# A graph-attention kernel: the uniform product of each pass cut to two rows by 65 columns and moved behind the first tile, four tiles in place of two without a second mask, and minus V made by VectorE

### What is the reference?

```python
h = jnp.maximum(_layernorm(x, axis=-1), 0.0)
h = jnp.einsum('bnd,hde->bhne', nodes_embed, W)
mask = (node_adj == t + 1).astype(h.dtype)[:, None]
weight = weight + mask * (e_src[:, :, t, :, None] + e_dst[:, :, t, None, :])
weight = jax.nn.leaky_relu(weight, negative_slope=0.01)
weight = jnp.where(node_adj[:, None] == 0, NEG, weight)
attention = jax.nn.softmax(weight, axis=-1)
dst = jnp.einsum('bhij,bhje->bhie', attention, h) + bias[None, :, None, :]
out = jax.nn.relu(dst) + h
...
out = (out - mu) / jnp.sqrt(var + EPS) * ln_gamma[None, :, None, :] + ln_beta[None, :, None, :]
```

### What was edited?

The uniform product reads two rows (the two 16-bit parts of the sum) and writes only the first 65 columns of the V half; it comes after the first tile's product with `mask`, which now starts the sums, and no longer in front of the pass. Its buffer `lone` loses the cleared half, and with it the clearing and a wait of the loading queue. TensorE's waits stand on its products, where a semaphore instruction of its own behind each wait (`wait_apart`) took them before. `WHOLE_J` goes from 2 to 4: four tiles of each output tile take `mask` by minus V and `at` by V, and the first half of `other` is made for 4 tiles instead of 6. VectorE, at the end of the fourth pass of the head before, makes minus V (now 4 tiles, 128x520) in place of ScalarE (2 tiles, 128x260); the first one is made ahead of the first pass, and doesn't wait for `rows_out` as ScalarE's did.

```diff
-        eps_row = sb(keep, "eps_row", [1, P], BF16)
+        eps_row = sb(keep, "eps_row", [2, P], BF16)
...
-        lone = [sb(keep, f"lone{i}", [1, 2, 2, AUG], F16) for i in (0, 1)]
+        lone = [sb(keep, f"lone{i}", [2, AUG], F16) for i in (0, 1)]
...
-                for i in (0, 1):
-                    last = nc.gpsimd.memset(lone[i][:], 0.0)
-                last.then_inc(sums_clear, 1)
...
-                    sp.wait_ge(sums_clear, 1)
...
-    WHOLE_J = 2
+    WHOLE_J = 4
...
-                    sums = hsum_dram[bass.ds(b, 1), :].rearrange("o (l h e) -> o h l e", l=2, h=HEADS)
-                    sp.dma_start(lone[q][:, 1, :, :], sums[:, h, :, :]).then_inc(uv_loaded[q], 16)
+                    sums = hsum_dram[b:b + 1, :].rearrange("o (l h e) -> (o l) h e", l=2, h=HEADS)
+                    sp.dma_start(lone[q][:], sums[:, h, :]).then_inc(uv_loaded[q], 16)
...
-                def negate_v(n, q):
-
-                    act.wait_ge(uv_loaded[q], 32 * (n // 2 + 1) + 16 * START)
-                    nc.scalar.activation(minus_v[q][:], uv[q][:, 0:WHOLE_J, COLS:2 * COLS], ACT.Copy,
-                                         scale=-1.0).then_inc(minus_made, 1)
...
-                        if j == 14 and more:
-                            negate_v(n + 1, q)
...
                 act.wait_ge(rows_out, 1)
-                negate_v(0, 0)
...
                     if u == 0:
-                        wait_apart(pe, uv_loaded[q], 32 * (n // 2 + 1) + 16 * START, pe_passed)
-                        wait_apart(pe, minus_made, done(n), pe_passed)
-                    wait_apart(pe, evacuated, freed(p, 2), pe_passed)
+                        pe.wait_ge(uv_loaded[q], 32 * (n // 2 + 1) + 16 * START)
+                        pe.wait_ge(minus_made, done(n))
+                    pe.wait_ge(evacuated, freed(p, 2))
                     sums = m_ps[u % 2]
-                    for it in range(UNIT_TILES):
-                        nc.tensor.matmul(sums[:, it, 0:2 * COLS], eps_row[:],
-                                         lone[q][:].rearrange("o k l e -> o (k l e)"), start=True, stop=False)
                     for m in range(halves):
-                        wait_apart(pe, others_done, done(halves * p + m), pe_passed)
+                        pe.wait_ge(others_done, done(halves * p + m))
                         for it in range(UNIT_TILES):
                             for j in range(half_tiles * m, half_tiles * (m + 1)):
                                 nc.tensor.matmul(sums[:, it, 0:COLS], tile_of(mask[u % 2], j, it),
-                                                 uv[q][:, j, 0:COLS], start=False, stop=False)
+                                                 uv[q][:, j, 0:COLS], start=j == 0, stop=False)
                                 if j < WHOLE_J:
                                     nc.tensor.matmul(sums[:, it, COLS:2 * COLS], tile_of(mask[u % 2], j, it),
                                                      minus_v[q][:, j, :], start=False, stop=False)
+                                    if j == 0:
+                                        nc.tensor.matmul(sums[:, it, COLS:COLS + AUG], eps_row[:], lone[q][:],
+                                                         start=False, stop=False)
                                     nc.tensor.matmul(sums[:, it, COLS:2 * COLS], tile_of(at[u], j, it),
                                                      uv[q][:, j, COLS:2 * COLS], start=False, stop=False)
                                     continue
...
+                def negate_v(n, q):
+
+                    dve.wait_ge(uv_loaded[q], 32 * (n // 2 + 1) + 16 * START)
+                    nc.vector.tensor_scalar(minus_v[q][:], uv[q][:, 0:WHOLE_J, COLS:2 * COLS], -1.0, None,
+                                            ALU.mult).then_inc(minus_made, 1)
...
+                    if u == 3 and n < heads - 1:
+                        negate_v(n + 1, 1 - q)
...
                 dve.wait_ge(first_bits, 1)
+                negate_v(0, 0)
```

More of the change, by code:

```diff
@@ L322, in rows_block @@
         first_max_done = sem(s, "first_max_done")
-        passed, sums_clear = sem(s, "passed"), sem(s, "sums_clear")
+        passed = sem(s, "passed")
         def half_of(r, l):
@@ L432, in load_first @@
                     sp.dma_start(uv0[:].rearrange("p t c -> p (t c)"), uv_dram[0:P, :]).then_inc(uv_loaded[0], 16)
-                    sp.wait_ge(sums_clear, 1)
                     sp.wait_ge(sum_stored, 16 * (START + batches - 2))
-                    sums = hsum_dram[0:1, :].rearrange("o (l h e) -> o h l e", l=2, h=HEADS)
-                    sp.dma_start(lone[0][:, 1, :, :], sums[:, 0, :, :]).then_inc(uv_loaded[0], 16)
+                    sums = hsum_dram[0:1, :].rearrange("o (l h e) -> (o l) h e", l=2, h=HEADS)
+                    sp.dma_start(lone[0][:], sums[:, 0, :]).then_inc(uv_loaded[0], 16)
                 def store_sum(b):
@@ L833, in edges_block @@
         h_loaded, x_loaded, y_stored = sem(s, "h_loaded"), sem(s, "x_in_loaded"), sem(s, "y_stored")
-        passed, pe_passed = sem(s, "passed"), sem(s, "pe_passed")
+        passed = sem(s, "passed")
         neg_ready, rho_ready, rows_out = sem(s, "neg_ready"), sem(s, "rho_ready"), sem(s, "rows_out")
```

### What did one profiled run look like?

The page is one execution under the profiler, slowest core; times in us unless marked ns, Lnnn a source line. Parts: engine busy times, 40 slices in busy tenths (PEclk is TensorE's granted clock), DMA queues, the critical chain, the costliest instruction groups (busy, mean ns, idle before and its releaser), DMA issues. The chain is left out here.

```text
span 1551.6 us, 44187 instructions
## 1 busy us (share of the span) xinstructions
PE 1378.5 (89%) x18864; PEld 1221.9 (79%) x18864; DVE 1436.2 (93%) x2519; ACT 1301.6 (84%) x1231; POOL 170.4 (11%) x125
## 2 busy tenths in 40 slices
PE   4989889738699999999999999999999999999990
PEld 3544454438599999999999899999999999998990
DVE  3989788977599999999999999999999999999994
ACT  2878788669599999999999999999999999999910
POOL 0444455610000000000000000000000000000000
PEclk9999999959799999999999999999999999999995
DMA  7799989994949886967888699769886976955001
GB/s 153 194 303 285 277 283 312 313 266 112 121 86 202 209 250 123 210 190 215 166 166 238 151 199 194 244 113 192 219 248 127 212 192 193 183 142 197 30 2 55
DMA packets 219938, 293.44 MB, mean 189 GB/s; under 512 B 147384, under 2 KB 149824, under 8 KB 207168
## 3 DMA queue, kind: packets, MB, share of 16 engines
q1 hardware_dynamic: 215280, 242.39, 50.6%
q0 software_dynamic: 4464, 48.24, 25.8%
HBM read 284.58 MB, written 138.16 MB: 272 GB/s over the span
## 5 line engine op out<-in xcount | busy, mean ns | idle before, releaser
L1088 PE MATMUL m_ps<-uv,mask 128*128 128x130 f16 x8192 | 1053.9, 222 | 47.3 <-DVE other L1136 32.5
L1000 ACT ACTIVATE bits<-s_row,neg_now 128x2048 int8<-128x2048 f32 x502 | 972.8, 1996 | 8.0 <-DMA s_row<-score_cols 3.9
L1096 PE MATMUL m_ps<-uv,other 128*128 128x130 f16 x7168 | 910.6, 223 | 1.9 <-issue 1.9
L1088 PEld LDWEIGHTS m_ps<-uv,mask 128*128 128x128 fp8e4 x8192 | 815.1, 100 | 76.0 <-issue 76.0
L1096 PEld LDWEIGHTS m_ps<-uv,other 128*128 128x128 fp8e4 x7168 | 706.3, 99 | 3.0 <-issue 3.0
L1130 DVE TENSOR_TENSOR mask<-bits,at 128x1024 int32<-128x1024 int32 x256 | 311.4, 1217 | 0.3 <-ACTq L1057 0.2
L1136 DVE TENSOR_TENSOR other<-mask,at 128x768 int32<-128x768 int32 (+1 forms) x256 | 277.7, 1085 | 0.0
L1093 PE MATMUL m_ps<-uv,at 128*128 128x130 f16 x1024 | 206.9, 224 | 0.0
L1091 PE MATMUL m_ps<-minus_v,mask 128*128 128x130 f16 x1024 | 206.6, 223 | 0.0
L561 PE MATMUL h_ps<-wx,normed_t 128*128 128x296 f32 x512 | 150.4, 440 | 29.6 <-DVE score L653 29.6
L1152 DVE SCALAR_TENSOR_TENSOR v_part<-m_ps,rho_now,v_part 128x130 f32<-128x130 f32 x512 | 144.5, 345 | 31.8 <-ACT v_part L1011 31.8
(11 more groups left out here) (88 smaller groups left out, 1038.2 us busy)
## 6 DMA issues: line engine op xcount, KB each, us to landing
uv_rows<-tables SPq DMA_DIRECT2D x32, 1040.0 KB, 8.0
uv<-uv_rows SPq DMA_DIRECT2D x32, 1040.0 KB
edge_pairs<-adj_dram POOLq DMA_DIRECT2D x32, 1024.0 KB, 14.7
s_row<-score_cols SPq DMA_DIRECT2D x32, 1024.0 KB, 8.4
h_rows<-haug SPq DMA_DIRECT2D x8, 2080.0 KB
h_own<-h_rows SPq DMA_DIRECT2D x8, 2080.0 KB, 18.3
xt<-x_dram SPq DMA_DIRECT2D x8, 2048.0 KB, 10.0
out_dram<-y SPq DMA_DIRECT2D x8, 2048.0 KB, 7.5
```

Source lines behind the costliest of these rows:

```text
L1000: one = nc.scalar.activation(of_node(bits[q][:].bitcast(I8), j), s_row[q][:], ACT.Sign, scale=-1.0, bias=neg_now[q][:, j:j + 1])
L1088: nc.tensor.matmul(sums[:, it, 0:COLS], tile_of(mask[u % 2], j, it), uv[q][:, j, 0:COLS], start=False, stop=False)
L1096: last = nc.tensor.matmul(sums[:, it, COLS:2 * COLS], tile_of(other[u % 2], j, it), uv[q][:, j, COLS:2 * COLS], start=False, stop=j == til ...
```

### How fast was the old version?

| what | value |
|---|---|
| time, median of 3 | 1554.37 us (1551.43 to 1557.17) |
| time of the profiled execution | 1553.65 us |
| its span in the profile | 1551.6 us |
| PE busy, share of the span | 1378.5 us, 89% |
| DVE (VectorE) busy | 1436.2 us, 93% |
| ACT (ScalarE) busy | 1301.6 us, 84% |
| POOL (GpSimd) busy | 170.4 us, 11% |
| mean granted TensorE clock | 0.951 of full speed |

### What did the forecast say?

VectorE was taken as the limit, with TensorE nearly level after the change. Counting 13 of VectorE's net 21 us plus 4 us at the start gave 17 us less: 1537 us, between 1522 and 1553.

### Faster or slower?

The edit cost 4.7% of the run time.

The changed kernel takes 1629.38 us (median of 4, 1621.31 to 1633.10) beside 1555.10 us of the kernel before on the same chip (median of 4): a ratio of 1.0473, 95% interval 1.0426 to 1.0521. It is slower by about 74 us. The profiled execution took 1632.18 us, its span is 1630.3 us.

What follows compares the result with a forecast made beforehand.

Steps and rivals of the forecast that it cites:

- The limit before: Edges block: VectorE sets the pace, busy 199.08 of 200 us; TensorE has about 3% of room, about 33 us idle.
- VectorE's saving: First half of `other`: 34 us less in 128 passes; minus V adds 13 us; net about 21 us, 13 counted.
- TensorE's added products: Four tiles instead of two: 8 more products a pass, 1024 in all at 62 ns, about 64 us more.
- The uniform product: On TensorE: a quarter of the columns, no place ahead of the pass, takes away about half of 78.9 us.
- The way to the other side: Uniform product stays nearly as dear; TensorE gains 54 us against 33 us room, becomes limit: about 1575 us; slower 0.13.
- The start: Start of the edges block: TensorE waited 32.4 us for minus V, now made earlier; 4 us less counted.

### Why was the prediction wrong?

The prediction was 1537 us, faster; the measured time is 1629.38 us. The main cause: the uniform product, of two rows, now stands alone in each chain of products of 128 rows, and TensorE pays 226 ns for it four times in a pass; with the 8 more products of each pass that makes TensorE, which had some room, the limit. With nothing else changed than zeros that pad this product to 128 rows, the kernel takes 1524.85 us, 105 us less and 1.7% under the kernel before. Of the 74 us that the change cost, some 35 lie in the ordinary passes and come straight from this; some 41 lie in a few long passes that appear at TensorE's new pace.

**The limit before: right, its room read too small.** The prediction took VectorE for the limit, busy 199 of 200 us, with about 3% of room in TensorE, 33 us. By the starts of its products TensorE had more: 136 products of 58.4 ns and 0.64 us for the uniform ones are 8.58 us of the 9.05 us of an average pass, which leaves 60 us in 128 passes. With the four small products put together the kernel has VectorE busy for 199 of 200 us again and takes 1524.84 us, 26 us less than before, which is about what left VectorE (25 us).

**VectorE's saving: right in size.** Forecast were 34 us less for `other` and 13 us more for minus V, measured 34 us (684 ns for 952 ns, 128 times) and 9 us (284 ns, 32 times). That this saving would come through only in part was wrong in both directions: all of it came with a cheap uniform product, none of it with the one in the change.

**TensorE's added products: right in size.** Forecast were 1024 products of 62 ns, 64 us; the steps are 58.5 ns, 60 us. Going back to two tiles, with the rest of the change, gave 1557.67 us.

**The uniform product: the step that failed.** The prediction held that a quarter of the columns, in the chain, would take away about half of its 78.9 us, some 40 us. In starts of products it went the other way, from 0.64 us in a pass to 0.90 us, 34 us more over 128 passes. The error was to price it by its columns. Before, the four products of one row stood together, and the group paid 153 ns to go in and 202 ns to come out once in a pass; these steps were in the trace of before, at both ends of the group, and were not read. In the chain of the changed kernel each one pays 151 ns in front and 131 ns behind, eight steps in a pass. The four put together take 0.32 us of a pass; padded to 128 rows, in the chain, 29 ns each. So the cost lies in going between products of few rows and of 128, and not in the columns, the 16-bit weights or the place by itself. The Trainium skill says, in "TensorEngine Tiling (Array Packing)", section "Key Properties", that changing the tiling mode drains the engine; whether a product of two rows counts as such a change no run shows, and if it does, the trace agrees, with 226 ns for each lone one. The Trainium skill says in "TensorE: Matmul & The Clock Gate", section "Step-by-step: what each phase is for", that weight loads are pulled ahead of products in flight when the row groups don't conflict or the load goes to the background weight buffer. The trace agrees for ordinary products, whose load starts a step ahead; the load of the uniform product and the one behind it start with their product, and which of the two conditions fails there no run shows.

**The way to the other side: named, but too small.** The prediction's strongest way to a slower kernel was this same step, a uniform product that stays dear and a TensorE that becomes the limit, at 1575 us. It took the price of before as the worst case and counted 54 us of added work against 33 us of room, where the steps give 94 us (60 and 34) against 60 us; and it counted only TensorE's own work. With that alone the changed kernel would be at about 1587 us: that is what it takes when the casts of adjacency rows are let go 25 us earlier, and every pass then takes 9.32 us, 144 products of 58.5 ns and four uniform ones of 226 ns.

**What no step had: the change of a batch.** The other 41 or 42 us lie in eleven long passes. Eight of them, with all but 2 us of it, fall where the adjacency of the next batch is brought by DMA transposes (the turning transfers) and a cast, by GpSimd's queue, that writes adjacency rows for later ones is in flight beside them or landed less than 5 us before. TensorE stands still nine times in these passes, for 29 us in all. Behind the pauses it runs for some 21 us at half clock, where a product takes 108 ns and not 58.5 ns, which costs some 10 us more; the two make nearly the whole loss. VectorE waits 51 us for the turned adjacency, but TensorE waits only 1.8 us for VectorE, so that this wait is not what costs the time. Of the pauses this stretch of the changed kernel's timeline (start, duration, idle time before) is the longest:

```profile
975.86 0.22 PE L1079 MATMUL m_ps<-uv,at 128*128 128x130 f16 x1
984.00 0.29 PE L1071 MATMUL m_ps<-uv,mask 128*128 128x130 f16 x1 [7.92 <-issue]
984.08 0.32 PE L1074 MATMUL m_ps<-minus_v,mask 128*128 128x130 f16 x1
```

The pause is in the middle of a chain whose operands were there. Eight of the nine pauses ended 1.4 to 1.5 us after a 16 KB packet of the instruction queue had landed, here at 982.6 us, and such packets came late: the one before this had started 20.3 us earlier, where the median distance is 7.9 us, and two others took 5.9 and 8.1 us where the median is 0.97 us. That TensorE ran out of instructions is read from these times; no run tested it apart from the transfers.

That the start of the casts matters is shown: with each cast 25 us earlier the kernel takes 1587.39 us, without a pause or a long pass, and the longest turning transfer takes 10.7 us where it took 20.0 us. That casts and turning transfers are in flight together is not enough: in that run the next cast still ran beside the last two turning transfers. With the uniform product of before, at 9.02 us a pass and with TensorE just as much the limit, a cast from 916.5 to 932.2 us ran beside two of them, and the profiled execution had no such pass. With the small product padded to 128 rows and TensorE slowed to 9.25 us a pass by two more full products behind each, pauses and waits came again and cost 22 us, so that the pace is enough for some of it. Why 9.3 us a pass bring the pauses and 9.0 us don't was not settled.

**The start: wrong, and small.** Forecast were 4 us from minus V made earlier. TensorE had waited 32.4 us for it before; now it waits 34.85 us for the first `other`, made only then, and its first `mask` product comes at 336.06 us and not at 336.98 us. The first copy of V sums is at 352.7 us where it was at 353.1 us.

### What carries over to other kernels?

Read the steps between the starts of products on both sides of any product of a different shape before you price or move it: a product of few rows (one and two here) costs its way in and out of the stream of full ones, so put such products together, or pad them to 128 rows with zeros, which here turned a kernel slower by 4.7% into one faster by 1.7%. When work goes from a limiting engine to one that is nearly as busy, count the second engine's whole pass in starts of its instructions, as the busy time of pipelined products hides such steps. And an engine that sets a new pace moves every transfer that hangs on it: look for pauses that come with the new times, away from the place that was changed.

### What did the runs show of the hardware that was not expected?

- A product of two rows by 65 columns among products of 128 rows took 226 ns of TensorE's time, twice the 114 ns of a step between the products of one row by 260 columns that stood together before; padded to 128 rows it took 29 ns.
- TensorE stood still for up to 8 us while a cast and turning transfers were in flight, and late packets of the instruction queue fit these pauses (16 KB packets of up to 8.1 us, and up to 20.3 us from the start of one to that of the next); with the casts 25 us earlier there was no pause, the longest of these packets took 2.4 us, and they started at most 13.6 us apart. In the kernel slowed to 9.25 us a pass a pause of 7.2 us ended the same way, though no packet there took over 1.8 us.
- After such a pause the products step at 108 ns (984.08 to 984.19 us) where they had stepped at 58: the granted clock there is half of full speed, 1.2 GHz for 2.4 GHz, from 978.5 to 988.7 us, with the pause from 976.1 to 984.0 us ahead of it. The clock over 900 to 1100 us was 0.97 with them and 1.00 in the same stretch without.
